# Another order of VectorE's work, of the transposes and of the weight loads ahead of the routed tiles

### What does this kernel compute?

```python
h = gelu_tanh(codebook[x] @ W1 + b1) @ W2 + b2            # hidden width 1024
h = h + mingru2(layernorm(h))                             # 2 layers, scan over 1024 steps, 2 sequences
n = layernorm(h)
idx = argmax(n @ Wg, axis=-1)                             # one of 8 experts per token
shared = (gelu(n @ w1s) * (n @ w2s)) @ w3s
final[t] = (gelu(n[t] @ W1[idx[t]]) * (n[t] @ W2[idx[t]])) @ W3[idx[t]]
out = h + shared + final
```

### What was edited?

Tables give other chunks to the state transposes, the last block's first transposes (now at the end of chunk 35), the second transposes, the logits and the weight pieces. All three shared weights get a place of their own and are loaded together. VectorE takes block 0's rows at chunk 9, and does statistics of three blocks, one scan and two normalisations between gating a shared chunk and rounding it; the choice of experts moves to the end of its chunk 43. The second eight scatters of sorted rows wait for the rounding of chunk 50, and the first row transposes move from chunk 54 to 55.

```diff
     QT = {7: 1, 15: 2, 23: 3}
-    X1T = {12: 0, 20: 1, 28: 2, 35: 3}
+    X1T = {12: 0, 20: 1, 28: 2}
+    X1T_END = {35: 3}
     UNIT = {13: (0,), 14: (1,), 16: (2,), 17: (3,), 21: (4,), 22: (5,), 24: (6,), 25: (7,), 29: (8,), 30: (9,),
...
     H0 = {15: 0, 23: 1, 31: 2, 37: 3}
-    ST_END = {20: 0, 28: 1, 35: 2, 39: 3}
-    X2T = {25: 0, 37: 1, 40: 2}
-    X2T_END = {41: 3}
-    LOG = {27: 0, 38: 1, 41: 2}
-    LOG_END = {42: 3}
+    ST = {21: 0, 29: 1, 36: 2}
+    ST_END = {39: 3}
+    X2T = {30: 0, 37: 1, 42: 3}
+    X2T_END = {40: 2}
+    LOG = {43: 3}
+    LOG_END = {31: 0, 38: 1, 41: 2}
     RANK = 44
-    ROW = 54
+    ROW = 55
...
     GRU_PIECE = {4: 0, 5: 1, 6: 2, 7: 3}
-    SPLIT_PIECES = {4: (0,), 5: (1,), 6: (2,), 7: (3,), 8: (4,), 9: (5,), 11: (6, 7), 13: (8,), 14: (9,), 16: (10,), 17: (11,),
-                    **{43 + n: (12 + n,) for n in range(12)}}
+    SPLIT_PIECES = {4: (0,), 5: (1,), 6: (2,), 7: (3,), 11: (4,), 12: (5,), 13: (6, 7), 14: (8, 9), 18: (10,), 27: (11,),
+                    **{44 + n: (12 + n,) for n in range(12)}}
...
         fetched = at("fetched", [P, TILES, D], F32, r_stage)
+        share_second = at("share_second", [P, WCH], F32, r_rows + 4 * K)
+        share_third = at("share_third", [P, WCH], F32, r_xb)
         xh = at("xh", [P, 2, KD, NB], F32R, r_xh)
...
             sp.dma_start(stage[:, 0, :], w1s).then_inc(share_land[0], 16)
-            sp.dma_start(stage[:, 2, :], w2s).then_inc(share_land[1], 16)
+            sp.dma_start(share_second[:], w2s).then_inc(share_land[1], 16)
+            sp.dma_start(share_third[:], w3s).then_inc(share_land[2], 16)
...
                 sp.dma_start(y_sorted[bass.ds(j * P, P), :], zero_row[:]).then_inc(y_zeroed, 16)
             sp.wait_ge(split_lo, 1)
-            sp.dma_start(stage[:, 0, :], w3s).then_inc(share_land[2], 16)
-            sp.wait_ge(split_lo, 3)
             sp.dma_start(stage[:, 0, :], ew1[0]).then_inc(early_land[0], 16)
...
             for t in range(TILES):
+                if t == TILES // 2:
+                    pool.wait_ge(h_lo, RANK + 7)
                 pool.indirect_dma_start(
...
                 pe.wait_ge(xn_done, BT * (b + 1))
-                if b < 2:
+                if b < 3:
                     pe.wait_ge(qT_lo, 2 * (b + 2))
-                elif b == 2:
+                else:
                     pe.wait_ge(logits_taken, 1)
-                else:
-                    pe.wait_ge(state_taken, 4)
                 for k in range(KD):
...
                 pe.wait_ge(xn2_done, (b + 1) * BT)
-                if b == 0:
-                    pe.wait_ge(qT_lo, 8)
-                elif b < 3:
+                if b < 3:
                     pe.wait_ge(state_taken, 2 * b + 4)
...
                     shared_up(c, 0)
+                if c in ST:
+                    state_transposes(ST[c])
                 if c in X1T:
...
                     unit(UNIT[c][1])
+                if c in X1T_END:
+                    x1_transposes(X1T_END[c])
                 if c in ST_END:
...
                         act.wait_ge(gru_lo, 2 * LAYERS)
-                    src = stage[:, 2 if j == 1 else 0, p * PIECE:(p + 1) * PIECE]
+                    src = (stage[:, 0, :], share_second, share_third)[j][:, p * PIECE:(p + 1) * PIECE]
                 else:
...
                     act.wait_ge(scanned, u - 1)
-                else:
-                    act.wait_ge(split_lo, 2)
                 act.activation(t_gate[:, u % 2, :], ps[:, K_BANK, :], ACT.Tanh, bias=bz_half[:, c:c + 1], scale=0.5).then_inc(t_done, 1)
...
                     act.preload_act_table(ACT.Gelu)
+                if c - 1 in X1T_END:
+                    x1_split_hi(X1T_END[c - 1])
                 if c - 1 in X2T_END:
...
                     x1_split_hi(X1T[c])
+                if c in H0:
+                    h0_split_hi(H0[c])
                 if c in X2T:
                     x2_split_hi(X2T[c])
-                if c in H0:
-                    h0_split_hi(H0[c])
                 if c == 12:
...
                     dve.wait_ge(split_hi, n // 4 + 1)
-                src = stage[:, j if s else 2 if j == 1 else 0, p * PIECE:(p + 1) * PIECE]
+                src = (stage[:, j, :] if s else (stage[:, 0, :], share_second, share_third)[j])[:, p * PIECE:(p + 1) * PIECE]
                 o = s * SLOT + j * WCH + p * PIECE
...
                 after_down = c % HC == LAG and c > HC
+                if c == 9:
+                    take_rows(0)
                 if after_down and b < BLOCKS:
-                    take_rows(b)
-                    row_stats(1, b)
-                    row_moments(1, b)
+                    if b:
+                        take_rows(b)
+                    if b < BLOCKS - 1:
+                        row_stats(1, b)
+                        row_moments(1, b)
                 if after_down and b >= BLOCKS:
                     add_rows(b - BLOCKS)
+                if c == 40:
+                    state_rows(3)
+                if c - 1 in LOG_END:
+                    take_logits(LOG_END[c - 1])
                 if c % HC == LAG + 1 and HC < c < MLP + HC:
                     normalise(1, b)
-                if c == 40:
-                    state_rows(3)
-                    row_stats(2, 3)
-                if c == 41:
-                    normalise(2, 3)
+                if c - 1 in X1T_END:
+                    x1_split_lo(X1T_END[c - 1])
                 if c - 1 in X2T_END:
...
                 if c >= MLP:
                     shared_gated(c)
+                    if c == 32:
+                        row_stats(2, 1)
+                        row_moments(2, 1)
+                    if c == 34:
+                        row_stats(1, 3)
+                        row_moments(1, 3)
+                    if c == 35:
+                        unit_scan(11)
+                    if c == 36:
+                        normalise(2, 1)
+                    if c == 40:
+                        row_stats(2, 3)
+                        row_moments(2, 3)
+                    if c == 41:
+                        normalise(2, 3)
                 chunk_lo(c)
-                if c - 1 in LOG_END:
-                    take_logits(LOG_END[c - 1])
-                    choose_experts()
                 if c == 5:
...
                     dve.wait_ge(dve_const, 1)
-                if c == 40:
-                    row_moments(2, 3)
-                if c - 1 in late_scan:
+                if c - 1 in late_scan and c < MLP:
                     unit_scan(late_scan[c - 1])
...
                     x1_split_lo(X1T[c])
-                if c in X2T:
-                    x2_split_lo(X2T[c])
                 if c in LOG:
...
                     h0_split_lo(H0[c])
-                if c in (21, 29, 36):
-                    state_rows((21, 29, 36).index(c))
+                if c in X2T:
+                    x2_split_lo(X2T[c])
+                if c in ST:
+                    state_rows(ST[c])
                 for u in UNIT.get(c, ()):
...
                         unit_scan(u)
-                if c in (22, 32, 36):
-                    row_stats(2, (22, 32, 36).index(c))
-                    row_moments(2, (22, 32, 36).index(c))
-                if c in (24, 33, 38):
-                    normalise(2, (24, 33, 38).index(c))
+                if c == 28:
+                    normalise(2, 0)
+                if c == 22:
+                    row_stats(2, 0)
+                    row_moments(2, 0)
+                if c == 38:
+                    row_stats(2, 2)
+                    row_moments(2, 2)
+                if c == 39:
+                    normalise(2, 2)
                 if c in W2_PIECE:
...
                     split_piece_lo(n)
+                if c == 43:
+                    choose_experts()
                 if c == RANK:
```

### Where does the old version spend its time?

One profiled execution on the slowest core, in us unless ns is written; L12 is line 12 of the kernel. 1 busy time (PEld: TensorE's weight loads), 2 busy tenths in 40 slices (PEclk: granted clock), 3 DMA queues, 4 the chain that ended last, 5 costly groups with the idle time before them and its releaser, 6 DMA issues.

```text
span 519.5 us, 9447 instructions
## 1 busy us (share of the span) xinstructions
PE 495.0 (95%) x2928; PEld 434.1 (84%) x2929; DVE 320.9 (62%) x529; ACT 248.6 (48%) x378; POOL 75.2 (14%) x97
## 2 busy tenths in 40 slices
PE   8999998979999799999999899999999999999994
PEld 6898887858887688898888789889898898898884
DVE  2568676767458576848654577743757477465335
ACT  3775774654472246333433645722754457263220
POOL 4430030000000000000760001000000010000470
PEclk9999999999999999999999999999999999999999
DMA  3984012000000000400442067351447074500234
GB/s 128 364 273 158 1 40 82 0 1 1 2 1 1 1 0 1 162 1 1 162 162 94 24 259 257 134 181 34 138 160 267 20 259 127 188 23 21 61 102 172
DMA packets 20586, 52.81 MB, mean 102 GB/s; under 512 B 3280, under 2 KB 14544, under 8 KB 16592
## 3 DMA queue, kind: packets, MB, share of 16 engines
q0 software_dynamic: 5328, 28.32, 15.5%
q1 hardware_dynamic: 15232, 24.15, 13.6%
HBM read 41.71 MB, written 10.75 MB: 101 GB/s over the span
## 4 chain that ended last, share of the span: by engine, by line
PE 72%; DVE 11%; ACT 6%; issue 5%; DMA 3%; POOL 2%; POOLq 0%; DVEq 0%; SPq 0%; ACTq 0%
PE ps L241 22%; PE ps L243 21%; PE ps L242 21%; PE ps L679 3%; POOL fetched L422 2%; PE ps L586 1%; DVE v_gate L1047 1%; ACT t_gate L815 1%; DVE hs L1064 1%; DVE stats L1015 1%; DVE hT L950 1%; DVE xn L1031 1%; ACT v_gate L819 1%; ACT a_gate L817 1%; DMA first_stage<-tok_w_in 1%
## 5 line engine op out<-in xcount | busy, mean ns | idle before, releaser
L950 DVE TENSOR_TENSOR hT<-ps,hT 128x512 fp32r<-128x512 f32 x64 | 44.1, 689 | 52.2 <-ACT hT L754 30.9
L241 PE MATMUL ps<-w_slots,xTp 128*128 (+1 forms) x160 | 64.2, 401 | 1.5 <-issue 1.5
L243 PE MATMUL ps<-w_slots,xTp 128*128 (+1 forms) x160 | 62.5, 391 | 0.0
L242 PE MATMUL ps<-w_slots,xTp 128*128 (+1 forms) x160 | 62.2, 389 | 0.0
L1260 DVE TENSOR_TENSOR w_slots<-stage,w_slots 128x2048 f32 x24 | 54.9, 2292 | 11.9 <-ACT w_slots L890 11.4
L765 ACT ACTIVATE hT<-ps 128x512 fp32r<-128x512 f32 x32 | 19.1, 598 | 65.5 <-DVE ps L956 65.5
L241 PE MATMUL ps<-w_slots,gTp 128*128 (+1 forms) x160 | 46.8, 293 | 0.0
L243 PE MATMUL ps<-w_slots,gTp 128*128 (+1 forms) x160 | 45.3, 283 | 0.0
L242 PE MATMUL ps<-w_slots,gTp 128*128 (+1 forms) x160 | 45.2, 283 | 0.0
L1241 DVE TENSOR_TENSOR g_buf<-ps,gelu_buf 128x512 f32<-128x512 f32 x40 | 26.8, 686 | 28.6 <-PE ps L243 28.6
L752 ACT ACTIVATE ps<-ps,b 128x512 f32<-128x512 f32 x32 | 21.1, 661 | 48.4 <-PE ps L243 48.4
(11 more groups left out here) (179 smaller groups left out, 1263.7 us busy)
## 6 DMA issues: line engine op xcount, KB each, us to landing
stage<-ew_in POOLq DMA_DIRECT2D x18, 1024.0 KB, 5.2
stage<-ew_in SPq DMA_DIRECT2D x6, 1024.0 KB, 5.2
x_sorted<-zero_row SPq DMA_DIRECT2D x23, 128.0 KB
x_row<-x_sorted SPq DMA_DIRECT2D x21, 128.0 KB, 2.0
y_sorted<-y_row SPq DMA_DIRECT2D x20, 128.0 KB, 1.7
out_rows<-fetched SPq DMA_DIRECT2D x3, 512.0 KB, 3.0
first_stage<-tok_w_in SPq DMA_DIRECT2D x1, 1024.0 KB, 4.9
first_stage<-tok_w_in SPq DMA_DIRECT2D x2, 512.0 KB, 5.1
```

Source lines behind the costliest of these rows:

```text
L241: pe.matmul(dst, lhs_hi, rhs_hi, start=start, stop=False, skip_group_check=shares_bank)
L242: pe.matmul(dst, lhs_hi, rhs_lo, start=False, stop=False, skip_group_check=shares_bank)
L243: return pe.matmul(dst, lhs_lo, rhs_hi, start=False, stop=stop, skip_group_check=shares_bank)
L950: dve.tensor_tensor(hT[:, c % RING, 1, :], ps[:, bank, :], f32(hT[:, c % RING, 0, :]), ALU.subtract).then_inc(h_lo, 1)
```

### How long did it take before?

| what | value |
|---|---|
| median of three runs (lowest) | 522.88 us (521.53) |
| profiled execution, its span | 521.16 us, 519.5 us |
| TensorE matmuls busy | 495.0 us (95%) |
| TensorE weight loads busy (beside matmuls) | 434.1 us (84%) |
| VectorE busy | 320.9 us (62%) |
| ScalarE busy | 248.6 us (48%) |
| ScalarE's rounded copy of a shared chunk, L765 | 598 ns |
| VectorE's rounding of a chunk, L950 | 689 ns, 64 of them |
| mean granted clock of TensorE | 0.995 of full |

### Did it help?

The edit saved 3.3% of the run time.

The kernel after takes 504.8 us (median, 504.32 to 505.59) where the kernel before took 523.15 in the same comparison (lowest 518.66): a ratio of 0.9665, with a 95% interval of 0.9637 to 0.9692, so it is faster by 17.5 us, 16.1 at the least (the two medians lie 18.35 us apart). One of the eight executions of before took 620.57 us; it counts in that median, which is 522.88 without it, and not in the ratio. The forecast was 511, with a range from 507 to 516.

The account below looks back on a forecast made before the run. TensorE was taken to bound the kernel, busy 495 of 519.5 us, so mostly its idle time could be won. Terms of 1.4, 3.5, 2.9, 2.2 and 1.6 us made 11.6, less 0.5: from about 522 to 511 us, range 507 to 516.

Parts of the forecast that it names:

- The largest term: Block 0's second normalisation and transposes, chunks 24/25 to 28/30: 3.5 us wait goes, plus 1.4 us of half clock.
- The state transposes: A chunk's up product (1.4 us) before them covers three waits for the projection's rounding, 2.9 us together.
- The term for rounded chunks: Half of 3.3 us of waits, 1.6 us, goes as statistics, scan and normalisations fill VectorE's wait for ScalarE.
- new waits at chunk 34: May cost 0.5 us, where 1.4 us of statistics exceed ScalarE's 0.6 us copy.
- The accumulator waits: Emptied-accumulator waits, 2.9 us, fall by 2.2: block 0's rows taken ahead of rounding, weight pieces leave chunks 16 and 17.
- the sum: Terms for waits and half clock make 11.6 us, less 0.5 at chunk 34, from about 522 us to 511.
- The way to slower: Some six insertions before rounding hold shared banks, about 1.5 us each, half clock returns, scatters late: about 534 us.

### Why was the prediction right in its direction and too small in its size?

**The main cause.** TensorE waited less. Ahead of the routed tiles, between 36 and 230 us, it idled for 13.0 us before and for 0.6 after; over the whole kernel its waits fell from 19.0 to 5.4 us with the same work on every engine. That is 13.6 of the 14.5 us between the two profiled spans. (1.3 of the 13.6 us stand near the start and come and go between traces.) Executions of the two kernels at like mean granted clocks lie 13.2 to 15.2 us apart. The rest of the measured 17.5 us goes with the clock, which is argued and not shown: the kernel before had a mean clock of 0.993 or less in eight of 14 executions, the kernel after 0.997 or more in nine of ten.

**The largest term was right.** The forecast named the 3.5 us wait of block 0's second transposes and about 1.4 us of half clock behind it, 1.7 at most. With block 0's second normalisation, transposes and logits alone moved in the kernel before, the time fell by 5.6 us (ratio 0.9892), the wait was gone and the clock in that stretch rose from 0.83 to 1.00. Read matmul by matmul, the half clock was 1.75 us.

**The state transposes were right in the wait.** Forecast 2.9 us; the trace with that move alone lost exactly that line of waits. The time fell by 4.8 us, and by 2.1 to 3.5 between executions at like clocks. The two moves together gave 7.0 us, 5.7 to 8.0 at like clocks: they add up within that spread.

**The term for rounded chunks was near in its size and wrong in its reason.** The forecast took 1.6 of 3.3 us off the waits for rounded chunks, because statistics, a scan and normalisations would run while VectorE waits for ScalarE. These waits fell by 1.9 us. But with that work put back behind the rounding they stayed away (1.2 us left, against 1.4 after), so the near figure was luck. The three that went, 1.0, 0.7 and 0.4 us, stood in the kernel before behind statistics or a normalisation that VectorE did ahead of gating the chunk, and both in the kernel after and in that run this work stands behind the gating. That this is what took them away is read from the traces; it was not tried alone.

**The work between gating and rounding cost 0.2 us and brought something else.** The forecast took off 0.5 us for new waits at chunk 34, where 1.4 us of statistics stand in a gap of 0.6. One of 0.2 us is there in the trace after, and gone with the work put behind the rounding. In that kernel the last block's first transposes waited 1.1 us and the third state transposes 0.7, and it took 507.21 us, 2.4 more than the kernel after. So the place in the gap brought a seventh of the gain, by earlier normalised rows and earlier state rounding, and was not the main cause.

**The accumulator waits were a little under-sized.** Forecast 2.2 us of 2.9; they fell to 0.3. With the weight pieces and block 0's row taking put back in the kernel after, it took 507.46 us, and 1.7 us of this wait stood between 36 and 100 us, against 0.2. Another 1.0 us of it stood in the kernel before behind a normalisation just ahead of the last block's rows, which now comes at chunk 36; that was not tried alone.

**The step that failed is the size of the sum, in two terms.** The first is the waits. The forecast added 11.1 us net; profiled execution to profiled execution it was 14.5 (521.16 to 506.65). The waits alone fell by 13.6 us where the sum had 9.7 (3.5 + 2.9 + 2.2 + 1.6 - 0.5). The missing 3.9 us are the 1.0 us of the last block's first transposes and the 0.4 us at the logits, which the sum left out without a reason; 0.4 more of the accumulator; 0.5 more of the rounded chunks, and 0.3 less of the new wait at chunk 34; and 0.9 us for the first gather and 0.4 for a weight piece near the start, which come and go between traces. (The clock gave back less than forecast between these two executions: 1.75 us of half clock went and 1.6 us came elsewhere. The other 0.75 of the 14.5 us stand neither in the list of waits nor in these stretches.)

The second term is the clock, counted at the one place where the profile of before shows it. That execution was among the quicker ones, 521.16 us against a median of 523.15; in eight of 14 other executions the mean clock was lower than its 0.995. The profiled execution of after is the one of ten with 0.994, with 1.6 us of half clock behind a gap that neither program changed. So 2.0 us on one side and 1.85 on the other are in the medians and not in the two profiles, and 14.5 becomes 18.35 between the medians. That these 3.85 us are the clock's is argued: no clock is known for the eight executions of before in this comparison. The forecast also started from 522 us, 1.15 below the median of 523.15.

The Trainium skill, in "TensorE: Matmul & The Clock Gate", section "What's actually happening", states that this clock has two rates and nothing between, and that the number of slow matmuls at a kernel's start differs between runs of one kernel. The traces agree on the rates, with 0.23 and 0.43 us for the same matmul. They show such a difference in mid-kernel too: the same gaps were followed by half clock in one execution and not in another.

**The way to slower did not come.** The forecast's way to 534 us asked that the inserted work hold the one pair of banks, at about 1.5 us for each of some six insertions, and that the held scatters arrive late for the first routed tile. The trace after has one wait of the first kind, 0.2 us, and none of the second; without the hold the kernel took 504.74 us, which is the same. (Six times 1.5 us on 522 is 531; the half clock and the scatters, for which the forecast named no price, would have to be the other 3.)

**What stays open.** About 4 us of the gain belong to what was not tried by itself: the statistics and normalisations no longer ahead of gating, the last block's first transposes at the end of their chunk, the logits at the end of theirs, and the order of the states ahead of the second transposes. That is an estimate, by subtraction from the spans at like clocks. Why a given gap is followed by half clock in one execution and not in another was not tried either.

### What carries over to other kernels?

Where one engine is busy for 95% and runs in order, list what it waits for, and give each wait a product of its own between the last producer and the consumer: here one chunk's up product of 1.4 us covered a wait of 1.1. Add up all the lines of that list, the short ones too, and compare the profiled execution with the median first; where it is among the quick ones, as here, the list may leave out something that most executions pay. A term can come out near its forecast for another reason, so put back the one thing that it rests on and see whether the wait returns. An engine that is busy for 62% can still take more work in its idle gaps, but moving where the bound engine waits was worth more than filling them.

### What was not expected of the hardware?

Half clock followed waits far shorter than the 3.5 us one: waits of 0.7 and 0.5 us, 1.7 us apart, were followed by matmuls of 0.63 us each where they take 0.39 at full clock. That was with the state transposes moved. The same two waits stand in the trace of the kernel before, with no half clock behind them. A gap of 1.4 to 1.5 us at the first routed tiles was followed by half clock in three of the eight traces (1.6 us of loss in that of the kernel after) and by none in the other five. What short waits cost beyond themselves therefore differs from one execution to the next: the span of the kernel before went from 517.8 us at a mean clock of 0.998 to 521.9 at 0.988. The mean clock tells how many such stretches an execution has: none in the traces at 0.997 to 0.999, one at 0.994 and 0.995, two at 0.991.

The Trainium skill, in "TensorE: Matmul & The Clock Gate", section "A second HAM failure mode: psum-queue depth-cycling", tells of a kernel whose short idle times between groups of matmuls moved the clock to and fro between its two rates. The two traces with the state transposes moved agree, with waits of 0.7 and 0.5 us ahead of the fall; in the trace of the kernel before, the same waits were followed by no fall.
